# Second attention in a four-image token mixer: scores as two 64-row matmuls into two PSUM banks, both query heads in one exponent tile, the causal mask of the maximum moved from the matmul to the reduction

## The chip, the cores and the metric

The kernel runs on one core of one Trainium2 chip. The metric is the device time of one launch in microseconds (us). Before the change three runs gave a median of 898.42 us (895.74 to 900.06). Durations in this text come from one profiled execution.

## The reference, cut to what matters

Four images go through tokenizer, attention 1, attention 2 and a mixture of experts. The part that the change touches is attention 2, causal, with four query heads and two key heads of 16 columns, over 1056 tokens:

```python
h = _rmsnorm(x, ln1_w)
q = (h @ wq.T).reshape(Bx, Tx, NH, HD).transpose(0, 2, 1, 3)    # NH = 4
k = (h @ wk.T).reshape(Bx, Tx, NKV, HD).transpose(0, 2, 1, 3)   # NKV = 2
v = (h @ wv.T).reshape(Bx, Tx, NKV, HD).transpose(0, 2, 1, 3)
q = q * cos + _rotate_half(q) * sin
k = k * cos + _rotate_half(k) * sin
k = jnp.repeat(k, NREP, axis=1)
v = jnp.repeat(v, NREP, axis=1)
scores = jnp.einsum('bhtd,bhsd->bhts', q, k) / jnp.sqrt(jnp.float32(HD))
scores = jnp.where(causal[None, None], scores, jnp.float32(-1e+30))
att = jax.nn.softmax(scores, axis=-1)
y = jnp.einsum('bhts,bhsd->bhtd', att, v)
```

Attention 1 is not causal, has one head of 64 columns and a bias by relative position.

## The kernel before, in words

**Passes.** The program has five passes over the images: a first one (tokenizer and weights), a start (attention 1 of image 0 alone), two turns of a loop and one more pass (attention 2 of an image together with attention 1 of the next, then the experts), and an end (attention 2 of the last image alone, then the experts). So attention 2 runs four times, three of them together with attention 1. Attention 1 runs four times. The engines take their instructions in the order of a list of steps that is written out by `attention_order` (from L160 on); every engine goes through the same list and issues its own part of each step, in order.

**Tokens** are cut into nine tiles, eight of 128 and the last of 32. Attention 2 takes its query tiles from 8 down to 0, and query tile i needs the key tiles 0 to i. For each query tile:

- `S2` (PE L665): scores with the queries as rows, for the maximum. Each head and each part of the keys (up to 512 columns; one part for tiles 0 to 3, two for 4 to 7, three for 8) is a matmul with 128 contraction rows into bank 0 or 1 in turn. Two key heads share the 128 rows of `fk`: each copy holds one head in its 64 rows and zeros in the others. The last part gets a second matmul that adds the causal mask (L674). DVE reduces each bank to a maximum (L1299). There are 60 such banks in a pass. A last small reduction (L1328), two POOL instructions, a transpose `T2` (L682) and a copy on ACT (L933) put the maximum into the queries `fqm`.
- `E2` (PE L687): scores again, with the keys as rows and the maximum taken off. Each head has its banks (2 or 3 in turn), with up to four key tiles of 128 query columns in each; the diagonal tile gets a mask matmul (L695). ACT turns each bank into exponents (L922) in a ring of 11 buffers: 56 exponent instructions in a pass.
- `V2` (PE L698): values times exponents, four heads in the four 32-column groups of the array, into bank 4. An fp32 matmul is two records in the trace: eight records for a key tile. Then ACT copies the sum (L952), `X2` transposes it (L716), and `O2` on DVE normalizes it.

What keeps a bank from being overwritten is in two helpers:

```python
def score_bank(g):
    if g >= 2:
        pe.wait_ge(s_red, g - 1)     # the reduction of two banks ago
    return bank[g % 2]
def exp_bank(g):
    if g >= 2:
        pe.wait_ge(s_exp, g - 1)     # the exponents of two banks ago
    return bank[2 + g % 2]
```

`S1`, `T1`, `E1`, `V1`, `X1`, `O1` are the same steps of attention 1, through the same banks 0 to 3; they begin five steps later than attention 2 (`A1_LATE`), so that they lie beside the query tiles 3 to 0 and go on alone after them.

**Order.** Step k of the list holds S2 of tile i0, E2 of tile i1 = i0 + 1 and V2 of tile i2 = i0 + 2. The list before starts with V2(i2) and T2(i1), puts E2 and the attention 1 steps behind them, and spreads the S2 and S1 matmuls evenly over all of it (L184 to L194).

Of the kernel before, what the change touches and what calls it, by code (L numbers as in the profile page):

```python
# [21 lines left out]
BF16 = mybir.dt.bfloat16  # L22
# [102 lines left out]
def a2_k(i):  # L125
    return key_groups(i, i)
# [38 lines left out]
def attention_order(one, two, late=0):  # L165
# [16 lines left out]
    for k in range(NT + 2 + late):  # L182
        i0, i1, i2, j0, j1, j2 = tile2(k), tile2(k - 1), tile2(k - 2), tile1(k), tile1(k - 1), tile1(k - 2)
        scores = sum((parts("S2", i0, a2_s, h) for h in range(NH)), []) + parts("S1", j0, a1_s)  # L184
        e2 = [parts("E2", i1, a2_k, h) for h in range(NH)]
        v2, v1, e1 = parts("V2", i2, a2_k), parts("V1", j2, a1_k), parts("E1", j1, a1_k)
        if i1 is not None:
            last = spread(e2[3], e1)
            rest = (v2 + step("T2", i1) + step("X2", i2) + step("T1", j1) + spread(e2[0] + e2[1] + e2[2], v1)
                    + step("O2", i2) + last[:2] + step("X1", j2) + step("O1", j2) + last[2:])  # L190
        else:
            rest = (v1 + step("T1", j1) + v2 + e1[:1] + step("X1", j2) + step("O1", j2) + e1[1:]
                    + step("X2", i2) + step("O2", i2))
        out += spread(rest, scores) if scores and rest else rest + scores  # L194
# [23 lines left out]
class Plan:  # L218
# [5 lines left out]
    def __init__(self, order):  # L224
# [5 lines left out]
        for at, s in enumerate(order):  # L230
            kind, i = s[0], s[1]
            self.first.setdefault(kind, at)
            if kind in ("S1", "S2"):
                self.score[s] = ns
                ns += 1
            if kind in ("E1", "E2"):
                self.exp[s] = nk
                assert nk < PT_RING or nk - PT_RING in self.used, "the ring of exponentials is too short"
                nk += 1
            if kind in ("V1", "V2"):  # L240
                nv += 1
                for e in [("E1", i, s[2])] if kind == "V1" else [("E2", i, h, s[2]) for h in range(NH)]:
                    self.used[self.exp[e]] = nv
# [20 lines left out]
def program(nc, A, out):  # L264
    ctx = ExitStack()
    with ctx:
# [20 lines left out]
        mask_s = sb("mask_s", [P, P], BF16)  # L287
        mask_t = sb("mask_t", [P, P], BF16)
        par = sb("par", [P, NPAR])
# [39 lines left out]
        fk = sb("fk", [P, 2, TOK], BF16)  # L329
# [90 lines left out]
        def run_pass(plan, by, b_tok):  # L420
# [13 lines left out]
            with nc.Block() as block:  # L434
# [39 lines left out]
                def _(pe):  # L474
# [190 lines left out]
                    def S2(i, h, n):  # L665
                        if PLACE[i] == h == n == 0 and plan.before("stack2", "S2"):
# [3 lines left out]
                        dst, diag = score_bank(plan.score["S2", i, h, n]), n == len(a2_s(i)) - 1  # L670
# [16 lines left out]
                    def E2(i, h, n):  # L687
                        taken(pe, "T2", i)
                        w, q0, dst = tokens(i), P * i, exp_bank(plan.exp["E2", i, h, n])
                        for jj, j in enumerate(a2_k(i)[n]):  # L690
                            kw, o = tokens(j), dst[0:tokens(j), w * jj:w * jj + w]
                            last = nc.tensor.matmul(o, fk[:, h % 2, P * j:P * j + kw], fqm[:, h // 2, q0:q0 + w],  # L692
                                                    start=True, stop=(j < i))
                            if j == i:
                                last = nc.tensor.matmul(o, identb[0:kw, 0:kw], mask_t[0:kw, 0:w], start=False, stop=True)  # L695
                        last.then_inc(s_st, 1)

                    def V2(i, n):  # L698
# [3 lines left out]
                        pe.wait_ge(s_exp, plan.exp["E2", i, NH - 1, n] + 1)  # L702
                        w = tokens(i)
                        for jj, j in enumerate(a2_k(i)[n]):
                            kw = tokens(j)
                            for h in range(NH):
                                g = plan.exp["E2", i, h, n]
                                last = nc.tensor.matmul(bank[4][32 * h:32 * h + 32, 0:w], vf[0:kw, j, h % 2, :],  # L708
                                                        pt[0:kw, g % PT_RING, w * jj:w * jj + w],
# [81 lines left out]
                def _(act):  # L791
# [132 lines left out]

                    def T1(i):
# [32 lines left out]
                    def up(t, c):  # L958
# [23 lines left out]
                        "E2": lambda i, h, n: exponents(plan.exp["E2", i, h, n], a2_k(i)[n], tokens(i), float(HD) ** -0.5),  # L982
# [8 lines left out]
                def _(pool):  # L991
# [14 lines left out]
                    def set_up():  # L1006
# [5 lines left out]
                        nc.gpsimd.memset(fk[:, :, :], 0.0)  # L1012
# [37 lines left out]
                    def S2(i, h, n):  # L1050
                        if h == NH - 1 and n == len(a2_s(i)) - 1:
# [74 lines left out]
                def _(dve):  # L1126
# [32 lines left out]
                    def fold(_):  # L1159
# [12 lines left out]
                        for dst, off in ((flipb, K_FLIP), (mask_s, K_MS), (mask_t, K_MT)):  # L1172
                            nc.vector.tensor_copy(dst[:, :], const_b[:, off:off + P])

# [109 lines left out]
                    def stack2(k):  # L1284
# [5 lines left out]
                        for g in range(NKV):  # L1290
                            last = nc.vector.tensor_copy(fk[FS * g:FS * g + FS, g, c0:c0 + n], o[FS * g:FS * g + FS, 0:n])
                        last.then_inc(s, 1)
# [30 lines left out]
                    def S2(i, h, n):  # L1323
                        w, g, m = tokens(i), plan.score["S2", i, h, n], len(a2_s(i))
# [237 lines left out]
```

## Time and profile before

| | |
|---|---|
| median of three runs | 898.42 us |
| the profiled execution's own time | 900.84 us |
| its span | 899.1 us |
| PE, DVE, ACT, POOL busy | 677.9, 515.6, 350.6, 137.4 us |
| granted TensorE clock, mean | 0.866 of full speed |

PE is TensorE's matmuls, PEld its weight loads, DVE VectorE, ACT ScalarE, POOL GpSimd. L with a number is a line of the kernel. A matmul's end is modelled: matmuls of a row overlap, and the step from one start to the next is what each costs.

### The profile page before, as it was taken

Reading aid. Unit: us, or ns where it says so; the run is one execution under the profiler, and the core shown is the slowest. Engines: PE = TensorE matmul, PEld = TensorE weight load, DVE = VectorE, ACT = ScalarE, POOL = GpSimd, SP = SyncE. Lnnn points to the kernel's source line nnn. Section 1 sums busy time; section 2 is a strip of 40 time slices with the busy share of each in tenths; the row PEclk is TensorE's granted clock in tenths of the full one; section 3 lists DMA queues with packets and bytes.
Section 4 is the critical chain, followed back from the end, with each engine's and each line's share of the span. In section 5 each row is a group of like instructions: output and inputs, shape, how many; then the busy total and the mean of one; then the engine's idle time right before and its main releaser. Section 6 shows DMA issues by size and latency. Waiting matters only on the chain. (4 is left out here: it accounts for less than half of the span.)

```text
span 899.1 us, 17762 instructions
## 1 busy us (share of the span) xinstructions
PE 677.9 (75%) x6975; PEld 473.8 (53%) x6991; DVE 515.6 (57%) x1240; ACT 350.6 (39%) x823; POOL 137.4 (15%) x251
## 2 busy tenths in 40 slices
PE   6647972587997588587997688687997587875596
PEld 6325641345665376345665377445665375453276
DVE  0553435475544768475544768665545877753566
ACT  0223323535633345345532434345643351454331
POOL 4130025000103231000112231000113310001100
PEclk9957995579999889879997788869997899798699
DMA  9405000050000000320000000000000000000000
GB/s 174 85 0 96 2 1 1 3 94 1 2 1 1 1 1 1 66 45 1 2 1 1 1 1 1 13 2 2 1 3 1 1 1 13 1 1 2 1 1 13
DMA packets 23848, 14.40 MB, mean 16 GB/s; under 512 B 14426, under 2 KB 23642, under 8 KB 23770
## 3 DMA queue, kind: packets, MB, share of 16 engines
q1 hardware_dynamic: 16426, 10.86, 6.6%
q10 hardware_dynamic: 7344, 2.42, 1.7%
q8 instruction: 59, 0.97, 0.5%
q14 instruction: 19, 0.16, 0.1%
HBM read 12.19 MB, written 1.09 MB: 15 GB/s over the span
## 5 line engine op out<-in xcount | busy, mean ns | idle before, releaser
L1299 DVE TENSOR_REDUCE pmax<-bank 128x1 f32<-128x512 f32 (+14 forms) x288 | 152.4, 537 | 121.7 <-PE bank L674 56.4
L922 ACT ACTIVATE pt<-bank 128x512 f32<-128x512 f32 (+4 forms) x328 | 141.2, 462 | 114.8 <-PE bank L640 39.5
L746 PE MATMUL bank<-ht_m,wt_hi 128*128 128x384 bf16 (+3 forms) x264 | 90.4, 349 | 38.4 <-DVE hid L1461 38.1
L764 PE MATMUL bank<-w2s,hid 128*128 128x128 f32 (+4 forms) x792 | 107.0, 280 | 4.5 <-DVE hid L1461 4.4
L764 PEld LDWEIGHTS bank<-w2s,hid 128*128 128x128 f32 (+2 forms) x792 | 102.6, 192 | 11.0 <-DVE hid L1461 5.9
L963 ACT ACTIVATE silu<-bank 128x384 f32<-128x384 f32 (+2 forms) x132 | 60.8, 463 | 113.7 <-PE bank L747 112.9
L671 PE MATMUL bank<-fk,fq 128*32 128x352 bf16 (+6 forms) x232 | 87.5, 382 | 22.6 <-PEq L1492 10.5
L1461 DVE TENSOR_TENSOR hid<-bank,silu 128x384 f32<-128x384 f32 (+2 forms) x132 | 67.1, 520 | 45.7 <-ACT silu L963 44.7
L747 PE MATMUL bank<-ht_m,wt_lo 128*128 128x384 bf16 (+3 forms) x264 | 89.3, 345 | 0.0
L692 PE MATMUL bank<-fqm,fk 128*128 128x128 bf16 (+1 forms) x720 | 69.8, 214 | 21.3 <-ACT pt L922 19.2
L692 PEld LDWEIGHTS bank<-fqm,fk 128*128 128x128 bf16 x720 | 44.4, 99 | 57.9 <-issue 47.0
L634 PE MATMUL bank<-qt,kt 128*128 128x128 bf16 (+1 forms) x324 | 62.5, 224 | 14.5 <-ACT qm L928 11.8
L746 PEld LDWEIGHTS bank<-ht_m,wt_hi 128*128 128x128 bf16 (+1 forms) x264 | 29.7, 112 | 62.2 <-DVE hid L1461 49.2
L1308 DVE CUSTOM_DVE_ANT_0 bank<-bank,relq 128x384 f32<-128x384 f32 (+6 forms) x60 | 33.3, 555 | 50.3 <-PE bank L611 49.9
L635 PE MATMUL bank<-qm,kt 128*128 128x128 bf16 (+1 forms) x324 | 62.0, 222 | 0.0
L1041 POOL TENSOR_SCALAR fqb<-rmax 128x4 bf16<-128x4 f32 (+1 forms) x36 | 8.7, 241 | 325.7 <-DVE rmax L1328 325.7
L650 PE MATMUL bank<-pt,v 128*64 128x128 f32 (+3 forms) x648 | 56.5, 283 | 0.5 <-ACT pt L922 0.5
L708 PE MATMUL bank<-pt,vf 128*32 128x128 f32 (+2 forms) x1440 | 46.6, 265 | 8.4 <-ACT pt L922 8.0
L634 PEld LDWEIGHTS bank<-qt,kt 128*128 128x128 bf16 x324 | 33.7, 104 | 28.8 <-ACT qm L928 16.7
L671 PEld LDWEIGHTS bank<-fk,fq 128*128 128x128 bf16 (+1 forms) x240 | 24.0, 101 | 44.1 <-issue 25.6
L650 PEld LDWEIGHTS bank<-pt,v 128*64 128x64 f32 (+1 forms) x648 | 37.2, 141 | 16.6 <-issue 11.0
L708 PEld LDWEIGHTS bank<-pt,vf 128*32 128x32 f32 (+1 forms) x1440 | 33.6, 113 | 15.7 <-issue 13.4
(241 smaller groups left out, 1246.9 us busy)
## 6 DMA issues: line engine op xcount, KB each, us to landing
xs<-in_x SPq DMA_DIRECT2D x8, 1024.0 KB, 11.0
hid<-in_w ACTq DMA_DIRECT2D x4, 320.0 KB
out_dram<-res SPq DMA_DIRECT2D x4, 192.0 KB, 2.3
pt<-bias_ext SPq DMA_DIRECT2D x1, 576.0 KB, 7.4
pt<-in_w ACTq DMA_DIRECT2D x1, 340.0 KB, 12.5
hid<-in_tok_w SPq DMA_DIRECT2D x1, 288.0 KB
out_dram<-res SPq DMA_DIRECT2D x4, 64.0 KB, 1.7
const<-in_const ACTq DMA_DIRECT2D x1, 244.5 KB, 3.1
```

What stands on the lines that cost most here:

```text
L634: nc.tensor.matmul(o, kt1[:, P * j:P * j + kw], qt[:, q0:q0 + w], start=True, stop=False)
L635: last = nc.tensor.matmul(o, kt2[:, P * j:P * j + kw], qm[:, q0:q0 + w], start=False, stop=(j > i))
L650: last = nc.tensor.matmul(bank[5][r0:r0 + C, 0:w], v1[0:kw, j, :], pt[0:kw, g % PT_RING, w * jj:w * jj + w], start=(j < 2), stop=(j >= NT ...
L671: last = nc.tensor.matmul(dst[0:w, 0:k1 - k0], fq[:, h // 2, q0:q0 + w], fk[:, h % 2, k0:k1], start=True, stop=not diag)
L692: last = nc.tensor.matmul(o, fk[:, h % 2, P * j:P * j + kw], fqm[:, h // 2, q0:q0 + w], start=True, stop=(j < i))
L708: last = nc.tensor.matmul(bank[4][32 * h:32 * h + 32, 0:w], vf[0:kw, j, h % 2, :], pt[0:kw, g % PT_RING, w * jj:w * jj + w], start=(j == 0 ...
L746: nc.tensor.matmul(dst, wt(wt_hi, first + c, r), ht_m[:, a:z], start=True, stop=False)
L747: last = nc.tensor.matmul(dst, wt(wt_lo, first + c, r), ht_m[:, a:z], start=False, stop=True)
L764: last = nc.tensor.matmul(dst[0:w, C * e0:C * (e0 + ne)], hid[0:r, t % 2, c, q0:q0 + w], w2s[0:r, C * blk:C * (blk + ne)], start=(c == 0), ...
L922: nc.scalar.activation(pt[0:kw, g % PT_RING, 0:m * w], bank[2 + g % 2][0:kw, 0:m * w], ACT.Exp, scale=scale_).then_inc(s_exp, 1)
L1299: nc.vector.tensor_reduce(parts[:, n:n + 1], bank[g % 2][0:w, 0:cols[1] - cols[0]], AX.X, ALU.max).then_inc(s_red, 1)
L1461: nc.vector.tensor_tensor(hid[0:r, t % 2, c, 0:z - a], bank[2 * pair(n) + 1][0:r, 0:z - a], silu[0:r, n % 3, 0:z - a], ALU.mult).then_inc( ...
```

## The change

It replaces, for attention 2 alone:

- `fk` loses its zero rows: key head 0 in rows 0 to 63, key head 1 in rows 64 to 127, in one copy.
- S2 issues, for one pair of query heads r and one part of the keys, two matmuls with 64 contraction rows, one for each key head, into both banks 0 and 1. It first waits for both banks.
- The mask of the maximum is no longer a matmul; DVE adds it in a `tensor_tensor_reduce` over the last part.
- E2 takes both query heads of a key head in one matmul of 256 columns, so a bank holds two key tiles instead of four, and it too fills both banks 2 and 3 at once after having waited for both. There are 22 such pairs in a pass. The diagonal mask is four matmuls of 64 rows.
- The list of steps is written anew where attention 2 takes part: V2, T2, X2 and T1 come first, then S2 and E2 in alternation with S2 one ahead, with the attention 1 steps spread between them.
- Small parts: the copy of `fk` is one instruction instead of two, the memset of `fk` goes, and four small copies and a memset for the masks are added at set-up.

```diff
-def key_groups(i, last):
-    n = 512 // tokens(i)
+def key_groups(i, last, heads=1):
+    n = 512 // (heads * tokens(i))
@@ attention_order
-        scores = sum((parts("S2", i0, a2_s, h) for h in range(NH)), []) + parts("S1", j0, a1_s)
-        e2 = [parts("E2", i1, a2_k, h) for h in range(NH)]
-        if i1 is not None:
-            last = spread(e2[3], e1)
-            rest = (v2 + step("T2", i1) + step("X2", i2) + step("T1", j1) + spread(e2[0] + e2[1] + e2[2], v1)
-                    + step("O2", i2) + last[:2] + step("X1", j2) + step("O1", j2) + last[2:])
...
-        out += spread(rest, scores) if scores and rest else rest + scores
+        s2 = sum((parts("S2", i0, a2_s, r) for r in range(NH // NKV)), [])
+        s1, e2, v2 = parts("S1", j0, a1_s), parts("E2", i1, a2_k), parts("V2", i2, a2_k)
+        v1, e1 = parts("V1", j2, a1_k), parts("E1", j1, a1_k)
+        first = v1 + e1[:1] + step("X1", j2) + step("O1", j2) + e1[1:]
...
+        both = [s2[:1]] + [s2[n:n + 1] + e2[n - 1:n] for n in range(1, max(len(s2), len(e2) + 1))]
+        other = [[x] for x in (spread(first, s1) if s1 and first else first + s1)]
+        body = spread(both, other) if other else both
+        out += v2 + step("T2", i1) + step("X2", i2) + step("T1", j1)
+        out += sum(body[:2], []) + step("O2", i2) + sum(body[2:], [])
@@ S2 on PE
-                        last = nc.tensor.matmul(dst[0:w, 0:k1 - k0], fq[:, h // 2, q0:q0 + w], fk[:, h % 2, k0:k1],
-                                                start=True, stop=not diag)
-                        if diag:
-                            last = nc.tensor.matmul(dst[0:w, q0 - k0:q0 - k0 + w], identb[0:w, 0:w], mask_s[0:w, 0:w],
-                                                    start=False, stop=True)
-                        last.then_inc(s_sc, 1)
+                        dst = [score_bank(plan.score["S2", i, r, n, g]) for g in range(NKV)]
+                        for g in range(NKV):
+                            rows = slice(FS * g, FS * g + FS)
+                            nc.tensor.matmul(dst[g][0:w, 0:k1 - k0], fq[rows, r, q0:q0 + w], fk[rows, k0:k1],
+                                             start=True, stop=True).then_inc(s_sc, 1)
@@ E2 on PE
+                        dst = [exp_bank(plan.exp["E2", i, n, g]) for g in range(NKV)]
+                        for jj, j in enumerate(a2_k(i)[n]):
+                            kw, last = tokens(j), [None, None]
+                            o = [d[0:kw, 2 * w * jj:2 * w * jj + 2 * w].rearrange("p (r q) -> p r q", r=2) for d in dst]
+                            for g in range(NKV):
+                                rows = slice(FS * g, FS * g + FS)
+                                last[g] = nc.tensor.matmul(o[g], fk[rows, P * j:P * j + kw], fqm[rows, :, q0:q0 + w],
+                                                           start=True, stop=(j < i))
...
@@ S2 on DVE
-                        reduce_group(g, pmax[0:w, i % 2, h, :], n, a2_s(i)[n])
+                        for h in range(2 * r, 2 * r + 2):
+                            g = plan.score["S2", i, r, n, h % 2]
+                            if n < m - 1:
+                                reduce_group(g, pmax[0:w, i % 2, h, :], n, cols)
+                                continue
+                            end = 512 - P + w
+                            dve.wait_ge(s_sc, g + 1)
+                            nc.vector.tensor_tensor_reduce(bank[g % 2][0:w, 0:nk], bank[g % 2][0:w, 0:nk], mask_s[0:w, end - nk:end], 1.0, LOWEST,
+                                                           ALU.add, ALU.max, pmax[0:w, i % 2, h, n:n + 1]).then_inc(s_red, 1)
@@ set-up and stack2
-                        nc.gpsimd.memset(fk[:, :, :], 0.0)
-                        for g in range(NKV):
-                            last = nc.vector.tensor_copy(fk[FS * g:FS * g + FS, g, c0:c0 + n], o[FS * g:FS * g + FS, 0:n])
+                        nc.vector.tensor_copy(fk[:, c0:c0 + n], o[:, 0:n]).then_inc(s, 1)
```

## Rows read from the trace of the kernel before

**Rows 1.** Busy time of stretches: start:end, length, busy of each engine (instructions), clock.

```profile
178.00:219.50 41.50, 34.13 (x471) 19.59 (x474) 27.72 (x58) 18.76 (x45) 2.28 (x10) 0.86 0.30 53
219.50:257.50 38.00, 35.28 (x472) 24.90 (x472) 20.48 (x69) 20.61 (x55) 4.16 (x19) 1.00 0.01 2
763.00:825.00 62.00, 47.98 (x692) 29.17 (x694) 34.88 (x84) 30.14 (x76) 4.10 (x18) 0.89 0.01 2
```

**Rows 2.** Groups by shape: busy us, mean ns of one, idle before and its releaser.

```profile
L922 ACT ACTIVATE pt<-bank 128x512 f32<-128x512 f32 x160 | 94.5, 597 | 83.9 <-PE bank L640 34.7 <-PE bank L635 24.1 <-PE bank L692 20.8
L922 ACT ACTIVATE pt<-bank 128x256 f32<-128x256 f32 x52 | 19.6, 382 | 16.3 <-PE bank L692 7.4 <-PE bank L640 4.5 <-PE bank L695 4.0
L1299 DVE TENSOR_REDUCE pmax<-bank 128x1 f32<-128x512 f32 x48 | 32.8, 691 | 18.9 <-PE bank L674 11.1 <-remote 6.0
L1308 DVE CUSTOM_DVE_ANT_0 bank<-bank,relq 128x512 f32<-128x512 f32 x12 | 8.3, 694 | 4.3 <-PE bank L611 4.1
L1308 DVE DVE_READ_ACCUMULATOR2_ANT pmax<- 128x1 f32 x48 | 6.8, 141 | 0.0
```

**Rows 3.** Timeline, last pass (attention 2 alone): start us, duration, what.

```profile
760.64 0.74 PE L671 MATMUL bank<-fk,fq 128*32 128x352 bf16 x2 [4.08 <-PEq L1492]
...
767.90 0.15 DVE L1328 TENSOR_REDUCE rmax<-pmax 32x4 f32<-32x12 f32 x1
...
782.82 1.08 PE L708 MATMUL bank<-pt,vf 128*32 128x128 f32 x32
...
823.26 0.43 PE L708 MATMUL bank<-pt,vf 128*32 128x128 f32 x8 [0.52 <-ACT pt L922]
```

**Rows 4.** Timeline, first loop turn: first S2, V2 of tiles 7, 5 and 1.

```profile
178.00 0.74 PE L671 MATMUL bank<-fk,fq 128*32 128x352 bf16 x2 [1.96 <-PEq L1492]
...
198.97 1.08 PE L708 MATMUL bank<-pt,vf 128*32 128x128 f32 x32
...
215.02 1.08 PE L708 MATMUL bank<-pt,vf 128*32 128x128 f32 x32 [0.48 <-ACT pt L922]
...
244.44 0.31 PE L708 MATMUL bank<-pt,vf 128*32 128x128 f32 x3
```

**Rows 5.** Timeline: exponents of tile 6, and a back-to-back pair of 512 columns.

```profile
203.46 0.38 PE L692 MATMUL bank<-fqm,fk 128*128 128x128 bf16 x4 [0.40 <-ACT pt L922]
...
203.94 0.98 ACT L922 ACTIVATE pt<-bank 128x512 f32<-128x512 f32 x2 [0.24 <-PE bank L692]
...
204.68 0.38 PE L692 MATMUL bank<-fqm,fk 128*128 128x128 bf16 x4 [0.45 <-ACT pt L922]
...
810.51 1.09 ACT L922 ACTIVATE pt<-bank 128x512 f32<-128x512 f32 x2 [0.19 <-PE bank L695]
```

**Rows 6.** Timeline: maximum reductions in pairs and the matmul released by one.

```profile
178.49 0.94 DVE L1299 TENSOR_REDUCE pmax<-bank 32x1 f32<-32x352 f32 x2 [6.80 <-PE bank L671]
...
179.05 0.48 PE L671 MATMUL bank<-fk,fq 128*32 128x352 bf16 x1 [0.31 <-DVE pmax L1299]
...
199.98 0.34 PE L671 MATMUL bank<-fk,fq 128*128 128x384 bf16 x1
...
200.35 0.56 DVE L1299 TENSOR_REDUCE pmax<-bank 128x1 f32<-128x384 f32 x1 [0.96 <-PE bank L671]
...
206.15 1.01 DVE L1299 TENSOR_REDUCE pmax<-bank 128x1 f32<-128x384 f32 x2
```

**Rows 7.** Timeline: from the second half of V2(7) to the first exponents of tile 6.

```profile
200.25 1.08 PE L708 MATMUL bank<-pt,vf 128*32 128x128 f32 x32
...
201.71 0.33 PE L716 MATMUL bank<-const,ot 128*128 128x128 f32 x1
...
202.23 0.56 PE L692 MATMUL bank<-fqm,fk 128*128 128x128 bf16 x7
```

**Rows 8.** Timeline: a 128-column matmul followed by V1 in 64-column groups.

```profile
231.62 0.22 PE L695 MATMUL bank<-mask_t,identb 128*128 128x128 bf16 x1
231.77 0.42 PEld L650 LDWEIGHTS bank<-pt,v 128*64 128x64 f32 x8
```

More of the change, by code:

```diff
@@ L125, in a2_k @@
 def a2_k(i):
[L126 removed]
+    return key_groups(i, i, NH // NKV)
 def spread(main, side):
@@ L241, in __init__ @@
                 nv += 1
-                for e in [("E1", i, s[2])] if kind == "V1" else [("E2", i, h, s[2]) for h in range(NH)]:
+                for e in [("E1", i, s[2])] if kind == "V1" else [("E2", i, s[2], g) for g in range(NKV)]:
                     self.used[self.exp[e]] = nv
@@ L663, in wt, with S2 @@
                         return w[:, k * P:k * P + n]
-                    def S2(i, h, n):
-                        if PLACE[i] == h == n == 0 and plan.before("stack2", "S2"):
+                    def S2(i, r, n):
+                        if PLACE[i] == r == n == 0 and plan.before("stack2", "S2"):
                             for k in range(6):
@@ L685, in T2, with E2 @@
                         last.then_inc(s_job, 1)
-                    def E2(i, h, n):
+                    def E2(i, n):
                         taken(pe, "T2", i)
-                        w, q0, dst = tokens(i), P * i, exp_bank(plan.exp["E2", i, h, n])
+                        w, q0 = tokens(i), P * i
+                        dst = [exp_bank(plan.exp["E2", i, n, g]) for g in range(NKV)]
                         for jj, j in enumerate(a2_k(i)[n]):
-                            kw, o = tokens(j), dst[0:tokens(j), w * jj:w * jj + w]
-                            last = nc.tensor.matmul(o, fk[:, h % 2, P * j:P * j + kw], fqm[:, h // 2, q0:q0 + w],
-                                                    start=True, stop=(j < i))
-                            if j == i:
-                                last = nc.tensor.matmul(o, identb[0:kw, 0:kw], mask_t[0:kw, 0:w], start=False, stop=True)
-                        last.then_inc(s_st, 1)
+                            kw, last = tokens(j), [None, None]
[4 more added lines that the diff above has]
+                                                           start=True, stop=(j < i))
+                            if j == i:
+                                for flip in range(2 if kw > FS else 1):
+                                    for g in range(NKV):
+                                        rows, direct = slice(FS * g, FS * g + FS), flip == g
+                                        pick, mask = (identb, mask_t) if direct else (ident_x, mask_x)
+                                        last[g] = nc.tensor.matmul(o[g], pick[rows, 0:kw],
+                                                                   mask[rows, 0:w].unsqueeze(1).to_broadcast([FS, 2, w]),
+                                                                   start=False, stop=(flip == 1 or kw <= FS))
+                        for g in range(NKV):
+                            last[g].then_inc(s_st, 1)
                     def V2(i, n):
@@ L923, in exponents, with exponents2 @@
                                              scale=scale_).then_inc(s_exp, 1)
+                    def exponents2(i, n):
+                        for g in range(NKV):
+                            exponents(plan.exp["E2", i, n, g], a2_k(i)[n], NH // NKV * tokens(i), float(HD) ** -0.5)
                     def T1(i):
@@ L1171, in fold @@
                         dve.wait_ge(s_masks, 16)
-                        for dst, off in ((flipb, K_FLIP), (mask_s, K_MS), (mask_t, K_MT)):
+                        nc.vector.memset(mask_s[:, 0:512 - P], 0.0)
+                        for dst, off in ((flipb, K_FLIP), (mask_s[:, 512 - P:512], K_MS), (mask_t, K_MT)):
                             nc.vector.tensor_copy(dst[:, :], const_b[:, off:off + P])
+                        for dst, src in ((ident_x, ident), (mask_x, const_b[:, K_MT:K_MT + P])):
+                            for a, z in ((0, FS), (FS, 0)):
+                                nc.vector.tensor_copy(dst[a:a + FS, :], src[z:z + FS, :])
                     def fold_values(_):
```

42 lines of the change are left out of this document (21 added, 21 removed).

## The prediction

> **What bounds the kernel now.** I read the busy time by stretches first. Beside attention 1 (219.5 to 257.5 us) PE is busy 35.3 of 38.0 us at the full clock: this is the one stretch in which PE work itself could be the limit. In the stretch of attention 2 alone before it, PE shows 34.1 of 41.5, DVE 27.7, ACT 18.8; in the last pass 48.0, 34.9 and 30.1 of 62 [rows 1]. There no engine is full, so the limit is how banks go round between PE and the two engines that empty them. The timeline shows it. For tile 8 the twelve reductions of 0.5 us fill 6 of the 7.26 us from the first matmul to the maximum [rows 3]: while DVE reads bank 0, PE fills bank 1. For tile 6 the exponents come at the pace of one bank's round: PE starts filling at 203.46, ACT starts at 203.94, an exponent of 512 columns takes 0.597 [rows 2], PE starts again at 204.68 [rows 5]. The round is 1.22 us, 0.60 of it exponent and 0.62 refill (0.14 to release PE, 0.38 of matmuls, 0.10 to start ACT). But two banks run half a round apart, so ACT loses only 0.24 a round, less than half of what PE needs for a refill. This offset is the thing that I follow through the change.
>
> **What the change does to it.** Both S2 and E2 now wait until both banks are empty, and fill both. The offset is gone: the engine that empties them stands through the whole refill.
>
> *Exponents.* A pair of 512 columns back to back takes 1.09 us [rows 5]; with the 0.62 refill the round is **1.71 us** for two banks instead of 1.22. I let the two 64-row matmuls run at the same time. No row here shows row groups; the nearest are the column groups: 32 records of V2 on 128 columns in four groups start within 1.08 - 0.27 = 0.81 us [rows 3], 26 ns each, when one stream of 128 columns at 2.4 GHz takes 53. If they don't, each refill is up to 0.2 longer; if they refill faster, it can't fall under the release and start of 0.24. The pairs are 22 a pass against 56 single exponents before, 44 instructions in all, and the columns are the same. By the 597 and 382 ns of 512 and 256 columns [rows 2] the fixed part is 0.17 us, so 12 fewer give 12 x 0.17 = 2.0 us of ACT a pass. That is work taken off an engine that waits; it is already in the pair's 1.09.
>
> *Maxima.* A pair of reductions takes 0.94 us at 352 columns, 1.01 at 384 [rows 6]; at 512 2 x 0.691 less the same overlap of 0.05 is 1.33 [rows 2]. The refill is 0.05 (reduction of 0.5 begun at 178.49, PE at 179.05) + 0.34 of matmul + 0.03 (PE ends 200.32, DVE starts 200.35) = **0.42 us** at 384 columns, 0.60 at the half clock of a stage's start, where the matmul is 0.48 [rows 6]. The fused mask costs 694 against 691 ns and an accumulator read of 141, of which I take 0.05, since it starts before its forerunner ends; bounds 0 and 0.14 each [rows 2], 36 a pass. I add 0.1 to a masked pair. The mask matmul that goes (36 a pass) freed DVE later by one issue step, about 0.06; its absence is in the 0.42.
>
> *Order.* V2 of tile i2 no longer has S2 beside it, and its last group waits for the last pair of exponents, 0.48 + 1.1 + 0.14 = 1.75 us after those matmuls if 512 wide (1.2 if 256). X2 waits for ACT's copy, as it did: V2's last matmul ends at 201.33, X2 starts at 201.71 [rows 7]. Now the first S2 pair stands behind X2, and the first E2 behind the second S2 pair, so a step opens with V2, 0.7 us to the first S2 pair, a whole S2 round, 0.15, and then (number of E2 pairs - 1) rounds of 1.71. Before, E2 started at 202.23, 0.9 after V2's end [rows 7]. PE's own mask work in E2 stays (four 256-column matmuls, two at a time, for four of 128).
>
> **The sum, last pass (attention 2 alone).** Step from V2 of tile 7 to V2 of tile 6: V2 is 64 records, 2.0 us, but its last group waits to 1.75, so it ends at 2.25; + 0.7 = 2.95; S2 round of 384 columns 1.01 + 0.42, to 4.4; + 0.15; three rounds of 1.71; + 0.1 = 9.8 us. In the same way:
> - 6 to 5 (V2 1.75, S2 320 columns 1.4, two rounds): 7.5.
> - 5 to 4 (V2 to 2.25, S2 512 masked 1.9, two rounds): 8.5.
> - 4 to 3 (1.25, S2 384 masked 1.55, one round): 5.45.
> - 3 to 2 (2.25, S2 256 masked 1.25, one round): 6.2.
> - 2 to 1 (1.45, S2 128 masked 1.0, none): 3.4.
> - 1 to 0 (V2 to 2.25, then T2, copy, one narrow exponent pair): 4.3.
>
> Sum 45.2; before, 823.26 - 782.82 = 40.4 [rows 3]: **+4.7 us**.
>
> Head of the stage, first S2 to V2(7). Tile 8 has six S2 pairs: 6 x (0.94 + 0.60) + 0.48 = 9.7 us to the maximum; before 767.90 - 760.64 = 7.3 [rows 3]. From there POOL, T2 and the first fill of 512 columns take 1.65, four S2 pairs of tile 7 are 4 x 1.33 + 3 x 0.47 + 0.2 for masks = 6.9, the maximum and POOL 0.9, the first S2 pair of tile 6 and its round 1.7, and three rounds of 1.71 with 0.3 around them: 16.6. Head 26.3 us; before 22.2 in the last pass [rows 3] and 21.0 in the first loop turn [rows 4], mean 21.6: **+4.7 us**, in all four passes.
>
> **The sum, three passes with attention 1.** V2(7) to V2(6) and to V2(5) are as above, 9.8 and 7.5. For the mixed ones I followed the new order step by step. In the step after V2(3): V2 1.0, X2 by 1.7, one V1 group and an S1 until 2.6, its reduction done 3.55, only then the S2 pair (it wants both banks), E1 from 4.3, its exponent done 5.9, only then the E2 pair, its exponents to 7.6, E1 in the bank freed first to 8.5, the next E2 pair 8.65, and V2 again at 9.4. The four from V2(5) to V2(1) come to 9.2, 8.3, 9.4 and 8.0. Here PE's saving shows nothing: S2 and E2 of tiles 4 to 0 lose 3.5 us of PE time a pass (5120 and 7680 columns halved, 16 masks), and PE waits for banks instead. Sum 52.2 against 244.44 - 198.97 = 45.5 [rows 4]: **+6.7 us**. From V2(1) on there is one narrow E2 pair, and attention 1 goes on in its old order: 0.
>
> **Small parts.** The memset of `fk` on POOL, the added copies on DVE and the merged copy of `fk` lie in set-up beside loads of weights and in the experts' stage: 0, at worst 1 us of set-up.
>
> Total: 4 x 4.7 + 4.7 + 3 x 6.7 = 43.6 us on the profiled execution's 900.84 (span 899.1) = 944.4. That execution is 2.4 above the median of 898.42, so the forecast is **942 us**, and with the unknown refills (0 to 0.1 less, 0.1 more in some 50 rounds a pass, half of them on the path) 927 to 957.
>
> One rule of the Trainium skill speaks against the change beyond my sum: TensorEngine Tiling (Array Packing), Tiling Modes, says that changing the tiling mode, not just the tile, drains the array. The nearest row is V1's 64-column weight load 0.15 after a 128-column mask matmul started [rows 8], against 0.053 from one such matmul to the next (four in 0.38, the last 0.22 [rows 5, 8]). With 0.1 a switch and some six switches in each of 15 mixed steps it would add 9 us, to 951.
> The same page, under Performance Considerations, says that tiling speeds up TensorE but not the emptying of PSUM; the trace agrees in that ACT's 0.60 is the larger half of the gap between two fills here.
>
> **Rivals.**
> - *PE was the bound, and the refill hides (faster).* For: PE 93% busy beside attention 1 [rows 1]. Place: the mixed steps and ACT's pace. It gives 3.5 us of PE and 2.0 of ACT a pass in three passes and 2.0 in the last, 18.5 us: 900.84 - 18.5 - 2.4 = 880 us. It decides if S2 and E2 rounds fall into the time in which the other engine works anyway, so that ACT and DVE don't stand in the refill. Against: attention 2 alone has PE far from full, and the pair wait is in the code.
> - *The loss is in attention 2 alone, the mixed steps gain.* The attention 1 steps between the pairs cover the refills, and PE's 3.5 us count: 4 x 4.7 + 4.7 + 3 x 1.3 (the two steps outside attention 1, 17.3 against 215.02 - 198.97 = 16.05 before [rows 4]) = 27.4, less 10.5 = 17: 915 us. For: full PE there. Against: single banks of attention 1 between pairs make a pair wait for their emptying.
> - *The clock falls too.* The stretches of attention 2 alone have 0.86 and 0.89 of the clock with PE busy 80% [rows 1]; with less matmul time between longer waits more of them may run at 1.2 GHz. The matmul share of a refill then rises as 0.34 to 0.48, about 0.2 us for 46 rounds and 4 us for V2: 13 us a pass; half of the time cold, four passes: 25 us, 966.
> - *The row groups don't run together.* Then the change does not do what it says: 0.1 to 0.2 in 22 E2 rounds a pass, 9 to 15 us: 951 to 957, inside the forecast's range.
>
> **How the numbers follow.** The forecast and the last rival 0.50; attention 2 alone 0.17; faster 0.17; clock 0.16. A measurement of this kernel tells 0.5%, about 4.5 us, from no change. Faster by more than that 0.16, the same 0.06 (the edge between the first two rivals), slower 0.78. The forecast's own range is 927 to 957; to hold 8 in 10 it has to reach to the clock rival above and some way to the faster one below: 888 to 968.
>
> **What would show it.** Right: ACT and DVE alternate a double run and a gap of 0.5 to 0.7 us, released by PE, through E2 and S2; V2(7) to V2(0) in the last pass takes near 45 us and the first S2 to V2(7) near 26; the mixed steps grow from 7 to over 8 us; PE's busy time falls while the span grows; stages without attention 2 keep their length. Wrong: gaps of 0.2 us or less; mixed steps under 7 us; a longer time in the experts' stage or in the start pass, where my sum has nothing.

## The result, and the profile after

The changed kernel takes **1004.3 us** (992.6 to 1007.5, four runs) against 899.2 us for the kernel before on the same chip: ratio 1.113, 95% interval 1.103 to 1.123. The direction of the forecast (942 us) was right and its size was not: +105 us where it said +43.6, outside the range of 888 to 968. The profiled execution took 1007.52 us with a span of 1005.7; it counts as a slow run (1.5% above the fastest, 992.6), but its mean clock, 0.771, is that of two others (0.770 and 0.775 at 1003.7 and 1004.8 us; the fastest had 0.796), so its trace stands for them.

The page after, busy time and the granted clock in 40 slices (tenths of 2.4 GHz):

```profile
PE 687.8 (68%) x6479; PEld 461.0 (46%) x6479; DVE 513.2 (51%) x1381; ACT 340.9 (34%) x775; POOL 135.3 (13%) x250
...
PEclk9858965565997899555897799655798897566599
```

DVE has about as much work as before (515.6 then), ACT 10 us less (350.6), and PE has 496 matmuls fewer, yet PE's busy time rose (677.9 before). The clock row says why: a mean of 0.771 for 0.866, with runs of 5 and 6 wherever attention 2 is. As the clock has two levels, 1.2 and 2.4 GHz, a mean of 0.771 over 1005.7 us means 2 x 0.229 x 1005.7 = 461 us at 1.2 GHz; before it was 241 us. Stretches after (start:end, length, busy of PE, weight loads, DVE, ACT, POOL, then the clock), the first two to be held against [rows 1]:

```profile
178.00:219.50 41.50, 20.28 (x252) 10.38 (x256) 21.39 (x60) 11.36 (x26) 1.81 (x8) 0.54 0.29 52
219.50:257.50 38.00, 29.66 (x292) 15.62 (x284) 14.79 (x54) 12.81 (x30) 2.21 (x10) 0.59 0.01 1
...
206.56:271.93 65.37, 48.74 (x526) 27.83 (x525) 25.86 (x96) 24.57 (x57) 3.98 (x18) 0.69 0.01 1
845.27:930.43 85.16, 47.98 (x562) 25.34 (x563) 36.17 (x121) 27.73 (x62) 4.06 (x18) 0.60 0.00 1
```

The third line is V2(7) to V2(1) of the first loop turn, the fourth the whole last pass up to V2(0). I now cut both traces at the same marks. Measured differences are sums over the passes:

| stage | passes | before | after | difference | forecast |
|---|---|---|---|---|---|
| head, first S2 to V2(7) | 4 | 87.0 | 117.1 | +30.1 | +18.8 |
| V2(7) to V2(1), beside attention 1 | 3 | 136.7 | 196.7 | +60.0 | +20.1 |
| V2(7) to V2(0), last pass | 1 | 40.4 | 55.9 | +15.5 | +4.7 |
| V2(1) to the last maximum of attention 1 | 3 | 129.3 | 134.2 | +4.9 | 0 |
| all else (set-up, experts) | | | | -3.9 | 0 |
| span | | 899.1 | 1005.7 | +106.6 | +43.6 |

The three parts for which I had a term have their sign right and came out 1.6 to 3.3 times as large. One step of it in the timeline, V2(7) to V2(6) of the first loop turn (start us, duration, what, and in brackets the idle time before it and what ended it):

```profile
206.56 3.52 PE L720 MATMUL bank<-pt,vf 128*32 128x128 f32 x64
206.64 1.08 ACT L934 ACTIVATE pt<-bank 128x512 f32<-128x512 f32 x2 [1.19 <-PE bank L704]
...
210.74 0.34 PE L676 MATMUL bank<-fk,fq 64*128 64x384 bf16 x2
211.11 1.02 DVE L1316 TENSOR_REDUCE pmax<-bank 128x1 f32<-128x384 f32 x2 [5.70 <-PE bank L676]
212.28 0.34 PE L676 MATMUL bank<-fk,fq 64*128 64x384 bf16 x2 [1.20 <-DVE pmax L1316]
212.44 0.40 PE L697 MATMUL bank<-fqm,fk 64*128 64x256 bf16 x4
...
214.19 0.66 PE L697 MATMUL bank<-fqm,fk 64*128 64x256 bf16 x4
...
216.15 0.61 PE L697 MATMUL bank<-fqm,fk 64*128 64x256 bf16 x4
216.83 1.08 ACT L934 ACTIVATE pt<-bank 128x512 f32<-128x512 f32 x2 [0.82 <-PE bank L697]
...
218.06 0.40 PE L697 MATMUL bank<-fqm,fk 64*128 64x256 bf16 x2 [1.30 <-ACT pt L934]
...
218.47 0.42 PE L704 MATMUL bank<-mask_t,identb 64*128 64x256 bf16 x1
218.82 1.08 PE L720 MATMUL bank<-pt,vf 128*32 128x128 f32 x16
```

The alternation is as described: double run, gap, double run; while V2's block runs, DVE stands 5.70 us. The step takes 12.26 us where the sum had 9.8. By its terms: from V2 to the first S2 pair 4.18 (2.95 in the sum, +1.23), the S2 round 1.54 (1.43, +0.11), the first E2 0.16 later (0.15), three E2 rounds 5.62 (5.13, +0.49), and from the last E2 pair to V2 0.76 (0.1, +0.66). In the step V2(4) to V2(3) of the last pass it is 7.64 us against 5.45: there the 40 records of V2(4) take 2.36 us at 1.2 GHz (I had 1.25), and the last E2 pair with its four masks 0.97.

### The profile page after: what moved, and what is told of

Same layout as the page of the kernel before. It is cut to its first block and busy times, and to the rows that moved or that the text cites. A ratio compares the mean times of both kernels' runs of the same rounds, so it can differ in the third digit from the quotient of the medians.

```text
span 1005.7 us, 16782 instructions
## 1 busy us (share of the span) xinstructions
PE 687.8 (68%) x6479; PEld 461.0 (46%) x6479; DVE 513.2 (51%) x1381; ACT 340.9 (34%) x775; POOL 135.3 (13%) x250
## 5 line engine op out<-in xcount | busy, mean ns | idle before, releaser
L934 ACT ACTIVATE pt<-bank 128x512 f32<-128x512 f32 (+3 forms) x280 | 132.4, 512 | 190.7 <-PE bank L697 78.6
L1316 DVE TENSOR_REDUCE pmax<-bank 32x1 f32<-32x352 f32 (+8 forms) x144 | 73.5, 536 | 129.5 <-PE bank L676 93.0
L676 PE MATMUL bank<-fk,fq 64*32 64x352 bf16 (+6 forms) x240 | 55.4, 449 | 103.2 <-DVE pmax L1316 52.9
L1350 DVE CUSTOM_DVE_ANT_0 bank<-bank,mask_s 128x384 f32<-128x384 f32 (+6 forms) x144 | 75.1, 563 | 83.0 <-PE bank L676 82.7
L637 PE MATMUL bank<-qt,kt 128*128 128x128 bf16 (+1 forms) x324 | 65.6, 233 | 19.3 <-ACT qm L944 13.2
L676 PEld LDWEIGHTS bank<-fk,fq 64*128 64x128 bf16 (+1 forms) x240 | 14.7, 98 | 135.3 <-DVE pmax L1316 69.8
L720 PE MATMUL bank<-pt,vf 128*32 128x128 f32 (+2 forms) x1440 | 69.8, 368 | 2.4 <-ACT pt L934 2.4
L638 PE MATMUL bank<-qm,kt 128*128 128x128 bf16 (+1 forms) x324 | 65.4, 232 | 0.0
L697 PE MATMUL bank<-fqm,fk 64*128 64x256 bf16 (+1 forms) x360 | 45.2, 339 | 26.6 <-ACT pt L934 26.3
L720 PEld LDWEIGHTS bank<-pt,vf 128*32 128x32 f32 (+1 forms) x1440 | 52.8, 159 | 18.8 <-issue 12.4
```

Source lines behind the costliest of these rows:

```text
L637: nc.tensor.matmul(o, kt1[:, P * j:P * j + kw], qt[:, q0:q0 + w], start=True, stop=False)
L638: last = nc.tensor.matmul(o, kt2[:, P * j:P * j + kw], qm[:, q0:q0 + w], start=False, stop=(j > i))
L676: nc.tensor.matmul(dst[g][0:w, 0:k1 - k0], fq[rows, r, q0:q0 + w], fk[rows, k0:k1], start=True, stop=True).then_inc(s_sc, 1)
L934: nc.scalar.activation(pt[0:kw, g % PT_RING, 0:m * w], bank[2 + g % 2][0:kw, 0:m * w], ACT.Exp, scale=scale_).then_inc(s_exp, 1)
L1316: nc.vector.tensor_reduce(parts[:, n:n + 1], bank[g % 2][0:w, 0:cols[1] - cols[0]], AX.X, ALU.max).then_inc(s_red, 1)
L1350: nc.vector.tensor_tensor_reduce(bank[g % 2][0:w, 0:nk], bank[g % 2][0:w, 0:nk], mask_s[0:w, end - nk:end], 1.0, LOWEST, ALU.add, ALU.max, ...
```

## Experiments

Pair waits are the waits for both banks of a pair, single waits those for each bank alone; 64-row and 128-row tell how many rows of the array (contraction rows) a score matmul uses, its height. All times are medians of four runs, each with the kernel before on the same chip (896.4 to 899.1 us). Two theories stood at the start: the **waits and the order** cost rounds, as in my sum, only more; or the **clock** is what I had missed, and the waits cost so much because they are passed at 1.2 GHz.

### Fillers on the changed kernel

```diff
+ # e1: in S2, ahead of each pair's wait, into unused columns of bank 5
+ for _ in range(4): nc.tensor.matmul(bank[5][:, 256:512], identb, rel_hi[:, 0:256], ...)
+ # e5: three of them, not ahead of a tile's first pair, one ahead of each V2 group and of X2
```

> Four extra matmuls of 128x128 on 256 columns into unused columns of bank 5 stand ahead of each S2 pair's wait, in attention 2 only; their result is used by nobody. Theory A (the 60 us that my sum missed are TensorE's clock: PE does less and waits longer, so the stage runs at 1.2 GHz): the granted clock of the stage rises from 0.60 towards 1, a block of V2 of tile 7 falls from 3.5 to about 2 us, and the time falls towards the sum at full clock, 940 to 965 us, though PE has 13 us more work a pass. Theory B (the missing time is array drains between 64-row, 32-column and full matmuls, or the new order alone): more matmuls and more mode changes can only add: 1004 us or more.

> The changed kernel with extra 256-column matmuls into unused columns of bank 5 where PE waits: three ahead of each S2 pair but the first of a tile, one ahead of each group of V2, one ahead of X2; nobody uses their result. Theory A (V2, now one unbroken stretch of 32-column matmuls, runs and ends at the half clock): V2 of tile 7 falls from 3.2 to 3.5 us to about 2.5 (four fillers of 0.11 in it), and the time from 992 of the first filler kernel to 965 to 980 us. Theory B (V2 alone in 64 records is slow for another reason than the clock): V2 of tile 7 stays over 3.2 us and the time at 985 to 1000 us.

e1: 991.9 us (1.106, 1.101 to 1.110), e5: 998.4 (1.113, 1.108 to 1.117). Neither forecast for e1 came (940 to 965, or 1004 and more), and e5 landed in its second range, 985 to 1000, with V2(7) at 4.5 us, the fillers in it. The added work costs and gives. Where it gives is seen in V2(7) to V2(1) of the first loop turn, here of e1, whose V2(7) fell to 1.96 us:

```profile
208.21:266.39 58.18, 45.28 (x586) 26.84 (x584) 25.77 (x96) 24.44 (x57) 4.09 (x19) 0.94 0.01 2
```

With the clock at 0.94 instead of 0.69 the stretch takes 58.2 us for 65.4. About 7 us of this pass thus go with the clock; over the three passes with attention 1 it is 17.7 us (179.0 for 196.7), as the third kept less of the gain (62.1 us). The head, at a mean clock of 0.59, stayed as long as before, 30.1 us for 29.3.

### Waits and order, one at a time (64-row matmuls)

```diff
- dst = [score_bank(plan.score["S2", i, r, n, g]) for g in range(NKV)]   # both banks first
  for g in range(NKV):
+     dst = score_bank(plan.score["S2", i, r, n, g])                     # e2, e4 (E2 likewise; e8: E2 alone)
...
- out += v2 + step("T2", i1) + step("X2", i2) + step("T1", j1)
- out += sum(body[:2], []) + step("O2", i2) + sum(body[2:], [])
+ out += spread(rest, scores) if scores and rest else rest + scores      # e3, e4: list as before
```

> Each S2 and E2 matmul waits for its own bank alone; bank g is filled, then bank g+1 (the two row groups then run one after the other). All else as in the changed kernel. Theory A (the wait for both banks costs one refill a round): rounds of E2 fall from 1.7-2.0 to about 1.25 us; some 50 rounds a pass, half on the path, 0.5 us each, four passes: 950 to 970 us. Theory B (the order of the list is the cost): V2 still stands alone with DVE and ACT idle, so 985 to 1000 us.

> The changed kernel's pairs, with the list of steps spread as in the kernel before (S2 and S1 spread over V2, E2 and the rest; last E2 pair among the E1 steps). Theory B (the order costs): 930 to 950 us. Theory A (the pair wait and the clock): V2 again has S2 pairs beside it and E2 starts earlier, about 1 us for each large query tile, 4 to 6 us a pass: 975 to 990 us.

> Both: each bank waited for alone, and the list spread as before. What is left of the change are the dense keys, the 64-row matmuls one after the other, the two query heads in one exponent tile (44 exponents a pass for 56), and the fused mask. If pair wait and order are all that costs: 885 to 905 us, about the kernel before. If the 64-row matmuls or the fused mask cost by themselves: 920 us or more.

> The changed kernel with only the E2 banks waited for one at a time; the S2 pairs still wait for both banks. The two splits together gave 957 us, 47 less than the change. If ACT's round was the longer one, as in my sum (1.71 against 1.5 us for the S2 pair), E2 alone brings most of it: 960 to 975 us. If the S2 pair's round is what holds the alternation, 985 to 1000 us.

e2, single waits: 957.5 us (1.070, 1.063 to 1.077). e3, old order: 952.5 (1.063, 1.056 to 1.070). e4, both: 912.3 (1.018, 1.014 to 1.023). Undoing either gives back about 50 us, undoing both 92; neither makes the other idle. e2 came as the first theory had it, e3 2 us above the second's range, and e4 between its two (885 to 905, 920 and more). In e2, e4 and e8 the diagonal mask of E2 changed too: one matmul on 128 rows for each bank instead of two on 64. e8, single waits in E2 alone: 996.8 (1.110, 1.105 to 1.115), only 7 us. A miss for me: I had 960 to 975. S2 and E2 pairs stand in turn in PE's queue, so the S2 pair's wait keeps the E2 pair in step even when E2 itself waits bank by bank. The trace of e8 bears this out: behind V2(7), E2 starts 0.16 us after each S2 pair, 1.64 and 1.52 us apart, and 1.22 us apart once no S2 pair is left.

### The masks

```diff
- nc.vector.tensor_tensor_reduce(bank[g % 2]..., mask_s..., ALU.add, ALU.max, ...)
+ reduce_group(g, pmax[0:w, i % 2, h, :], n, cols)     # e7: the mask of the maximum left out
```

> The changed kernel with a plain reduction where the fused mask stood: the causal mask of the maximum is left out. It prices the fused mask: by my sum 0.1 us a masked pair, 18 pairs a pass on the path, four passes: 7 us, so 995 to 1000 us against 1004; if the accumulator read is paid in full (0.14 each), 20 us, 985 us; if DVE is off the path, 1004 us.

e7: 999.5 us (1.112, 1.105 to 1.119). The medians differ by 5 us, within the spread of the runs, so the time alone gives no price for the mask on DVE. In the traces the head of a pass is 28.7 us for 29.3, in all four passes alike: 2.4 us. The paid-in-full case (985 us) is out.

### More work on PE without pauses

```diff
+ if i >= 5: filler(1)       # e6 = e4 with one 256-column filler ahead of each S2 matmul and V2 group
```

> The kernel with each bank waited for alone and the list spread as before (912 us), with one filler of 256 columns ahead of each S2 matmul and of each V2 group for query tiles 8 to 5 only; nobody uses the result. Theory A (the 16 us it still loses against the kernel before are the clock, at 0.5 to 0.74 where the kernel before has 1.0, because PE has less to do at the head of the stage): the step of tiles 6 and 5 falls from 10.8 to about 8 us and the time to 890 to 902 us. Theory B (the 64-row matmuls one after the other and the E2 pairs cost it): 912 us or more.

960.9 us (1.070, 1.066 to 1.073), 49 us **more** than e4. The stretch 187 to 215 us of e6:

```profile
187.00:215.00 28.00, 27.23 (x223) 10.32 (x222) 13.91 (x35) 6.73 (x15) 1.36 (x6) 0.50 0.16 27
```

PE is busy 27.2 of 28 us and the clock stays at 1.2 GHz. So idle PE is not the whole story. The 49 us themselves need no more than added work: the trace has 188 matmuls more than e4's, and a filler takes 0.11 us at the full clock and 0.21 at 1.2 GHz (twice the 0.053 of 128 columns), 20 to 40 us, and 312 more changes of tile shape (below). The low clock of a busy PE turned the next runs to the height of the matmuls.

### The height of the score matmuls

```diff
  # e9: the kernel before, S2 and E2 (e14: E2 alone) on the 64 rows of their key head, zeros left out
- nc.tensor.matmul(dst, fq[:, h // 2, q0:q0 + w], fk[:, h % 2, k0:k1], ...)
+ nc.tensor.matmul(dst, fq[FS*(h%2):FS*(h%2)+FS, h // 2, ...], fk[FS*(h%2):FS*(h%2)+FS, h % 2, ...], ...)
  # e10: the changed kernel, e11: e4, with fk padded by zeros, 128 rows, the mask of the maximum on PE
+ fk = sb("fk", [P, 2, TOK], BF16)
+ nc.tensor.matmul(dst[g], fq[:, r, q0:q0 + w], fk[:, g, k0:k1], start=True, stop=not diag)
```

> The kernel before with one edit: its second attention's score matmuls (S2, E2) read only the 64 rows of their key head and leave out the 64 zero rows; the counts of columns, the waits, the banks and the order stay. So only the height of these matmuls differs. If matmuls on 64 rows by themselves let the granted clock fall, the stretch 199 to 257 us, at 1.00 in the kernel before, shows 0.5 to 0.8 and the time rises by 10 to 40 us (909 to 939). If the low clock of the changed kernel comes from the waits and the order alone, the granted clock stays within 0.03 of the kernel before (0.866 over the span) and the time within 5 us of it.

> The changed kernel with its pair waits, its order and its one exponent for two query heads kept, but with the score matmuls on all 128 rows again (keys padded with zeros, the two key heads one after the other) and the mask of the maximum added on PE as before. It doubles PE's time for scores. If the height of the matmuls holds the clock down, the clock of the stage rises towards 0.9 and the time falls to 945 to 985 us in spite of the doubled work. If order and waits alone make PE idle and the clock low, the time is at or above 1000.

> The version with each bank waited for by itself and the list spread as before (912 us), with its score matmuls on all 128 rows of zero-padded keys and the mask of the maximum on PE. What is left of the change is the exponent of both query heads in one product (44 exponents a pass for 56). If 64 rows cost the 912 version its clock, this one lies at or below the kernel before: 880 to 900 us. If the height is nothing, it keeps 905 to 920.

> New order, each bank waited for by itself, score matmuls on 128 rows (zero-padded keys, mask of the maximum on PE). Beside e10 (982, with pair waits) and e11 (883, with the order before). If waits and order each cost as much at a high clock as with 64 rows, 930 to 940. If the pair waits are what costs once the clock is up, 885 to 900. If the order is, 965 to 980.

> Order before, both banks waited for ahead of a pair, score matmuls on 128 rows. If waits and order each cost as much, 925 to 940. If the pair waits are what costs, 965 to 980; if the order is, 885 to 900.

> The kernel before with only E2's score matmuls on the 64 rows of their key head (S2's stay on 128). If the clock falls with the share of work on 64 rows, the time lies between the kernel before (897) and e9 (970): 915 to 950, with a granted clock between 0.80 and 0.86. If it takes S2's wide matmuls (up to 512 columns) to lower it, 895 to 905.

e9: **969.5 us** (1.080, 1.076 to 1.084), where only the rows read by a matmul differ from the kernel before. The clock fell as the first theory had it (0.77 from 199 to 257 us), but +72 us is more than its 10 to 40, so it missed something too. e14, half of that: 931.1 (1.039, 1.035 to 1.042). e10: 982.4 (1.092, 1.087 to 1.097), below the changed kernel although PE does each pair's two heads one after the other. e11: **883.0 us** (0.984, 0.981 to 0.987), 1.6% below the kernel before. e10, e11 and e14 fell into the ranges of their first theories. e12 is e10 with single waits: 913.3 (1.019, 1.015 to 1.022); e13 is e10 with the old order: 951.0 (1.059, 1.055 to 1.064).

| us | single waits, old order | single waits, new order | pair waits, old order | pair waits, new order |
|---|---|---|---|---|
| 64-row matmuls | 912 (e4) | 957 (e2) | 953 (e3) | 1004 (the change) |
| 128-row matmuls | 883 (e11) | 913 (e12) | 951 (e13) | 982 (e10) |

The rows of the table differ in more than height: above, DVE adds the mask of the maximum, below PE does. With 128 rows the new order costs 30 us and the pair waits 68, in either company; neither of the extremes that I had set for e12 and e13 came, nor quite the even split. The 68 are not all at a high clock: the mean is 0.836 in e13, where it is 0.876 in e11 and 0.875 in e12, so pair waits cost clock with 128 rows too. Another part of the 68 is the fill: four E2 matmuls take 0.60 us there and 0.40 in two row groups, which 64 rows give back. V2(7) to V2(1) of e10, to be held against the third line of the changed kernel above:

```profile
207.20:264.99 57.79, 42.01 (x538) 26.37 (x538) 24.54 (x72) 24.35 (x57) 3.98 (x18) 0.97 0.01 1
```

Two ways to a high clock, e1's fillers and e10's full height, bring the stretch to the same 58 us, though e10's longer fills are in it. Over the three passes e10 has 171.7 us for 196.7; its heads gain nothing (118.6 us in all for 117.1).

### Height, or changes between heights?

e9 alters the height, but also how often PE goes from one tile shape to another. I counted neighbours among the matmul records whose rows or column group differ: 532 before, 987 in e9, 900 in e14, 960 in e6, 648 in e4, but 513 in the changed kernel (its E2 masks are on 64 rows too).

```diff
+ # e15 (rows = 64 of the key head), e16 (rows = all 128): the kernel before, ahead of each S2 and E2 group
+ nc.tensor.matmul(dst[0:w, 0:2], fq[rows, h // 2, q0:q0 + w], fk[rows, h % 2, k0:k0 + 2], start=True, stop=True)
```

> The kernel before; ahead of each of the 116 S2 and E2 groups of a pass, behind its wait, one matmul of 2 columns on 64 rows into the same bank, overwritten by the group's own 128-row matmuls. So the array changes between 64 and 128 rows as often as in e9 (970 us), while all score work stays on 128 rows. If the changes cost e9 its time (0.1 us each) and its clock, this one comes to 950 to 980 with a clock of 0.78 to 0.83. If the height of the matmuls does, it comes to 905 to 925 with a clock above 0.84.

> The control of e15: the same 2-column matmuls on 128 rows, with no change of the array's rows. Both theories: the added instructions alone, 464 in the run at 0.03 to 0.06 us of PE each, 900 to 920. The difference from e15 is the price of the changes alone.

e15: 962.8 us (1.073, 1.069 to 1.077), e16: 908.7 (1.012, 1.008 to 1.016). The two differ in nothing but the rows of a 2-column matmul. Their timelines, e15 first:

```profile
238.51 0.22 PE L676 MATMUL bank<-mask_s,identb 128*128 128x128 bf16 x1
238.66 0.17 PE L693 MATMUL bank<-fqm,fk 64*128 64x2 bf16 x1
238.77 0.40 PE L697 MATMUL bank<-fqm,fk 128*128 128x128 bf16 x4
```

```profile
228.24 0.22 PE L676 MATMUL bank<-mask_s,identb 128*128 128x128 bf16 x1
228.29 0.17 PE L693 MATMUL bank<-fqm,fk 128*128 128x2 bf16 x1
228.32 0.38 PE L697 MATMUL bank<-fqm,fk 128*128 128x128 bf16 x4
```

From start to start, 0.15 and 0.11 us with a change of rows, 0.05 and 0.03 without: **0.10 and 0.08 us a change**, at the full clock. e15 has 1337 changes, 805 more than e16; 54 us for them is 0.067 each. This mean is no pure price, because the clock is in it. The time came as the theory of the changes had it (950 to 980 us), the clock, 0.834, just above its 0.83, and 29 of the 54 us arose in the heads, where e15 never left 1.2 GHz. The first head of e15, then of e16:

```profile
178.03:208.58 30.55, 27.87 (x235) 14.55 (x237) 17.28 (x32) 8.27 (x19) 0.91 (x4) 0.50 0.40 71
```

```profile
178.15:201.45 23.30, 20.08 (x235) 10.50 (x238) 16.62 (x32) 8.15 (x20) 0.91 (x4) 0.60 0.52 93
```

The same head has 0.72 in the kernel before (20.97 us) and 0.50 in e9 (25.49 us). So with all score work on 128 rows, the changes of rows kept the clock lower in the head, 0.50 for e16's 0.60. Behind V2(7), where the clock of e15 is high, its 509 more changes cost 21.7 us, 0.043 each. By that price the changes are about 16 of the 51 us that e9 loses behind V2(7) (362 more changes than before); this is an estimate.

For the rest of e9 behind V2(7) there is the clock. The stretch 219.5 to 257.5 us of e9, then of e15:

```profile
219.50:257.50 38.00, 37.14 (x386) 21.32 (x385) 17.45 (x49) 18.32 (x45) 3.08 (x14) 0.82 0.01 2
```

```profile
219.50:257.50 38.00, 37.20 (x484) 24.62 (x479) 19.40 (x56) 19.62 (x48) 3.27 (x16) 1.00 0.01 3
```

PE is busy 37 of 38 us in both. Here e15 changes rows more often and keeps 2.4 GHz; e9, whose score matmuls are half as high, does not. From V2(7) on, in all four passes, e9 spends 108 us at 1.2 GHz, e15 12 and the kernel before none. So each can hold the clock down, the changes in the head and the height behind it. Over the whole run e9 is at 1.2 GHz for 396 us by its mean of 0.795, e15 for 318 (0.834), e16 for 242 (0.866).

## Why the prediction was wrong, point by point

Three runs cut the whole difference into parts. e11 against before: one exponent for two query heads, -14 us. e10 against e11: pair waits and order, +99. The change against e10: dense keys on 64 rows, with the masks that go with them, +22, in spite of the shorter fills. That these add to +107 is no test, as each run is the next one's start; and the parts depend on the path: by e4 it is -14, then +29 for 64 rows and the masks, then +92 for waits and order. On both paths waits and order are the most of it.

- **The mechanism (offset gone, engines in turn): right.** At the full clock an E2 round is the 1.71 us of the sum, PE's fills 1.70 apart and ACT's double exponents as well:

```profile
224.48 0.40 PE L697 MATMUL bank<-fqm,fk 64*128 64x256 bf16 x4
224.95 1.09 ACT L934 ACTIVATE pt<-bank 128x512 f32<-128x512 f32 x2 [2.18 <-PE bank L697]
226.18 0.40 PE L697 MATMUL bank<-fqm,fk 64*128 64x256 bf16 x4
226.65 1.08 ACT L934 ACTIVATE pt<-bank 128x512 f32<-128x512 f32 x2 [0.62 <-PE bank L697]
```

  The row groups run together (four matmuls of 256 columns in 0.40), so that rival is out. Tile 8's maximum came 9.57 us after the first S2 (9.7 in the sum), a masked pair of 448 columns takes 1.27 for 1.16 unmasked (+0.11, 0.1 in the sum).
- **The clock: the step that failed first.** I let the half clock end with tile 8's scores and took full-clock durations from there, as in [rows 5] and [rows 7]; "the clock falls too" stood as a rival at 966 with 0.16. It happened. V2(7) took 3.52 us for the 2.0 of the sum, E2 rounds up to 1.99, S2 fills of 512 columns 0.61. In the head two S2 rounds of tile 7 took 4.23 us (2 x 1.80 in the sum); its maximum came 9.35 us after tile 8's (8.55 in the sum), and from there to V2(7) it took 10.33 us for 8.0. These 0.8 and 2.3 are the head's missing 3, all of it at 1.2 GHz. My reason for the rival, longer waits of PE, was not the only cause: the height of the matmuls is another (e9 against e15). The rival's 25 us on top leave the result 38 us away, so the clock is not all of the miss. Of the 63 us that my sum was short (106.6 less 43.6), e1 and e10 tie 18 and 25 to it beside attention 1, and 1.5 and 5.4 in the last pass; in no head did a run with pair waits and new order leave 1.2 GHz for more than a part, and its share there was not measured.
- **"+ 0.1 at the end" of a step: mis-sized.** Between ACT's release of the banks and V2 stand the last E2 pair and four mask matmuls, 0.43 to 0.54 us in e1 at the full clock and 0.75 to 0.97 in the changed kernel at 1.2 GHz. I had written that PE's mask work stays and gave it no place on the path. At the full clock that is 0.3 to 0.4 more in six steps, about 2.5 us a pass.
- **V2 of tiles 6 to 3.** I counted V2's block under the wait for its last exponents (1.75). With the clock at 1.2 GHz the block itself is the longer (2.79 us for 48 records), and DVE, all its S2 work behind it, waits for it.
- **The mixed steps at the full clock: too short.** In the first loop turn the stretch was 65.4 - 52.2 = 13.2 us longer than the sum. About 7 of that go with the clock (e1). Of the 6 that e1 has left, 3.6 are in two steps: V2(4) to V2(3) took 10.48 us for 8.3, at a clock of 0.82, and V2(3) to V2(2) 10.82 for 9.4 at the full clock. In the second the S2 pair, which waits for both banks behind attention 1's scores, began 4.09 us after V2 and not 3.55. The rest is in the four other steps, 0.5 to 0.8 each, as the term above has it.
- **The tail of a pass, 0 in the sum:** +4.9 in three passes; set-up and experts -3.9. Together nothing, as said, by cancellation.
- **"PE's busy time falls": wrong.** It rose by 10 us, since each of its fewer matmuls ran longer.
- **Changes of tile shape.** By the Trainium skill, TensorEngine Tiling (Array Packing), Tiling Modes, a change of mode drains the array; e15 and e16 agree, with 0.10 and 0.08 us. My size of 0.1 holds at the full clock; the count did not: the changed kernel has 513 changes for 532, so the 9 us that I weighed are not in its time.
- **Faster, and loss in attention 2 alone: out.** The mixed steps lost most. The faster rival's saving exists (e11, -14 us; I had 8 for ACT's part), but only without pair waits, new order and 64 rows.

What stays open: how the 22 us of the dense keys divide into clock, masks and shorter fills; how the clock's fall in the changed kernel divides between low matmuls and idle PE, each seen by itself (e9 against e15; e1) but not there; and how the heads' 11 us over the forecast divide between the clock and the rest.

## What to carry to other kernels

A wait for two banks at once turns two engines that overlap into two that take turns; it and a list that opens with one engine's block cost 68 and 30 us here with 128-row matmuls. Zeros in the rows of a matmul were not waste here: leaving them out made none of six versions faster (2 to 72 us slower, the 2 within the spread), cost up to 0.1 us at each change of shape, and cost clock. Of such a change keep the part that stands alone: one exponent over two query heads, with single waits, the old order and 128 rows, gave 883 us:

```profile
PE 672.8 (76%) x6559; PEld 454.6 (52%) x6559; DVE 508.4 (58%) x1240; ACT 342.5 (39%) x775; POOL 137.4 (16%) x251
...
PEclk9856995569999989969998789969998899798799
```

## What the hardware showed that I had not expected

- A busy PE did not always get 2.4 GHz, and the height of its matmuls made a difference: with PE busy 37 of 38 us in both, the granted clock was 0.82 with 64-row score matmuls (e9) and 1.00 with 128-row ones (e15).
- Changes between heights did too, in another stage: 2-column matmuls on 64 rows between 128-row ones kept each head of e15 at 1.2 GHz for 30.6 us, with PE busy 27.9 of them; the same on 128 rows (e16) gave 0.60.
- A change of the rows between neighbouring matmuls delayed each by 0.08 to 0.10 us at full clock, even for a matmul of 2 columns.
- PE busy 27.2 of 28 us stayed at 1.2 GHz where 64-row and 128-row matmuls alternate (e6).
